# Linear attention on one Trainium2 core: sums of squares one pair later, value products between the last key transposes, inverse norms in two halves

## The chip, the cores and the metric

The kernel runs on one core of a Trainium2 chip. The metric is device time in microseconds (us) of one execution. A core has five engines that each run their own list of instructions in order and wait for one another through semaphores: TensorE (PE in the profile, its weight loads PEld), VectorE (DVE), ScalarE (ACT), GpSimd (POOL) and SyncE (SP). TensorE writes into PSUM, which has eight banks of 128 partitions by 512 fp32 numbers; the kernel addresses them as `bank(0)` to `bank(7)`.

## The reference

Eight sequences of 512 tokens and 128 features go through eight layers, each `x = x + layer(layernorm(x))`: attention, mixture of experts, attention, mixture of experts, linear attention, adapter experts, relative attention, adapter experts. The change touches the fifth, cut here to what is computed:

```python
def _l2norm(a):
    n = jnp.sqrt(jnp.sum(a * a, axis=-1, keepdims=True))
    return a / jnp.maximum(n, 1e-12)
keys    = _l2norm((x @ Wk) split into H=16 heads of DM=64)
values  =          x @ Wv  split likewise
queries = _l2norm( x @ Wq  split likewise)
beta = sigmoid(x @ Wbeta)                     # one number per token and head
decay = jnp.exp(jnp.minimum(log_decay, 0.0)) * mask      # mask: s >= t
kq = einsum('bhtd,bhsd->bhts', queries, keys) / sqrt(DM)
out = einsum('bhts,bhsd->bhtd', kq * decay, values) + beta[..., None] * values
return out @ Wout
```

Since `cum_log` only falls, `log_decay` is not negative wherever the mask is one, so `decay` is the mask. The kernel therefore needs, for every token, the masked scores within its own block of 128 tokens and the sum of the key-value products ("states") of the later blocks.

## The kernel before, in words

The program runs four turns of a hardware loop. A turn takes two sequences, a and b, through all layers; in the linear attention stage it works on sequence a and then on b, so the stage runs eight times (`lin(0)` and `lin(1)` in each turn). Nothing is scheduled by a tool: the order on each engine is the order of the code in `pe_lin` (TensorE), `act_lin` (ScalarE), `lin` (VectorE) and `pool_lin` (GpSimd), and counting semaphores tie them together.

One stage has these parts. A "pair" is a pair of heads, 128 rows of the transposed queries or keys; there are `NC2` = 8 of them, and `NT` = 4 blocks of 128 tokens.

- Pair loop (L1171 to L1183). For each pair TensorE makes the query product into bank 0 and the key product into bank 1 (L1174). ScalarE copies each out (L727) and squares the query copy (L732). TensorE then multiplies the squares with `pair_of`, which sums them per head (`sum_squares`, L1157, into bank 6). From the fifth pair on, TensorE also transposes key columns back to rows (`key_rows`, L1167, into banks 2 and 3 in turn); VectorE copies them out (L1657, semaphore `l_kr`), GpSimd squares them (L533), and VectorE sums the squares (L1650). In the sixth pair stands the transpose of the other sequence's normalized rows (`pe_norm`, L857, into bank 7; ScalarE copies it, semaphore `xnT_ok`).
- Tail. Key rows 4 to 7 follow, then a wait until all eight are copied out, since the eight value products (L1190) use the same banks 2 and 3. ScalarE copies values out (`value_rows`, L722, semaphore `l_vr`); after the second of them it waits for the sums of squares (L1662, `l_ssc`) and takes the square root of all norms, queries' and keys', with a table load ahead of it (L738).
- Inverse norms. VectorE refines the square roots and inverts them, eight dependent instructions over 128 x 128 numbers (L1668 to L1676; the last over the queries' half alone). `l_inv[:, 0]` is the queries' half, needed by `scale_out`; `l_inv[:, 1]` is the keys', needed by `scale_values`.
- Output loop over the pairs c. TensorE: `scores(c)` (L1201, banks 0 and 1), `states(c)` (L1214, banks 2 and 3), `outputs(c - 1)` (L1229 and L1233, banks 4 and 5), `transposes(c - 3)` (L1244). VectorE: `mask_scores(c)` (L1692), `scale_values(c + 2)` (L1682), `sum_states(c)` (L1700, L1701), `scale_out(c - 1)` (L1709). TensorE starts `scores(c)` when VectorE has masked the scores before.
- Output projection (L1260), and the add to x.

`fill(eng, bk, count)` (L848) issues `count` matmuls of constants, 128 x 512 in bf16, whose result nobody reads.

Of the kernel before, what the change touches and what calls it, by code (L numbers as in the profile page):

```python
# [29 lines left out]
ALU = mybir.AluOpType  # L30
# [57 lines left out]
def build(nc, a_x, a_wq, a_wk, a_wv, a_wo, b_wattn, b_wout, m_ws, m_bs, m_wg, m_wu, m_wd,  # L88
# [10 lines left out]
    with ExitStack() as ctx:  # L99
# [153 lines left out]
        def bank(n):  # L253
            return psum[:, n, :]
# [194 lines left out]
        def lin_call(n):  # L449
            return n + 8  # L450
# [263 lines left out]
        def act_lin(eng, n):  # L714
            eng.wait_ge(l_bz, n + 1)
            eng.activation(l_beta[:, :, :], bank(6)[:, 0:NT * H].rearrange("p (t h) -> p t h", t=NT),
                           ACT.Exp, scale=-1.0).then_inc(l_be, 1)

            def value_rows(i):
                eng.wait_ge(l_vp, NC2 * n + i + 1)  # L720
                half, t = i // NT, i % NT
                eng.activation(l_v[:, t, 512 * half:512 * half + 512], bank(2 + i % 2), ACT.Copy).then_inc(l_vr, 1)  # L722

            for i in range(2 * NC2):
                dst = (l_qT, l_kT)[i % 2][:, i // 2, :]
                eng.wait_ge(l_pq, 2 * NC2 * n + i + 1)
                eng.activation(dst, bank(i % 2), ACT.Copy).then_inc(l_qk, 1)  # L727
                if i % 2 == 0:
                    eng.wait_ge(l_qk, 2 * NC2 * n + i + 1)
                    if i >= 4:  # L730
                        eng.wait_ge(l_ss, NC2 * n + i // 2 - 1)
                    eng.activation(l_sq[:, i // 2 % 2, :], dst, ACT.Square).then_inc(l_sqr, 1)  # L732
                if i == NC2 + 3:
                    act_norm(eng, lin_call(n) + 1, 7)
            for i in range(2):
                value_rows(i)
            eng.wait_ge(l_ssc, n + 1)
            eng.activation(l_inv[:, :, :, :], l_ssum[:, :, :, :], ACT.Sqrt).then_inc(l_norm, 1)  # L738

            for i in range(2, NC2):  # L740
                value_rows(i)

            def columns(c):
                eng.wait_ge(l_oT, NC2 * n + c + 1)
                eng.activation(l_kT[:, c, :], bank(6 + c % 2), ACT.Copy).then_inc(l_oTs, 1)

            for c in range(NC2):
                eng.wait_ge(l_stp, NC2 * n + c + 1)
                if c >= 2:
                    eng.wait_ge(l_o, NC2 * n + c - 1)  # L750
                else:
                    eng.wait_ge(l_zero, n + 1)
                for r in range(2):
                    own = slice(DM * r, DM * r + DM)
                    i = eng.activation(l_st[own, c % 2, :, own],
                                       bank(2 + c % 2)[own, 0:(NT - 1) * P].rearrange("p (u d) -> p u d", d=P)[:, :, own],
                                       ACT.Copy)
                i.then_inc(l_sts, 1)
                if c >= 2:
                    columns(c - 2)  # L760
            columns(NC2 - 2)
            columns(NC2 - 1)
# [85 lines left out]
        def fill(eng, bk, count):  # L848

            moving = relT[:, :, :].rearrange("p a b -> p (a b)")[:, 0:T]  # L850
            for _ in range(count):
                eng.matmul(bank(bk), identb[:, :], moving, start=True, stop=True)  # L852
# [289 lines left out]
        def pe_lin(eng, n):  # L1142
# [28 lines left out]
            for i in range(2 * NC2):  # L1171
                if i >= 2:
                    eng.wait_ge(l_qk, 2 * NC2 * n + i - 1)
                eng.matmul(bank(i % 2), (wq_l, wk_l)[i % 2][:, P * (i // 2):P * (i // 2) + P], xnT[:, :],  # L1174
                           start=True, stop=True).then_inc(l_pq, 1)
                if i == NC2:
                    eng.wait_ge(x_done, 2 * lin_call(n))
                if i == NC2 + 2:
                    pe_norm(eng, lin_call(n) + 1, 7)
                if i >= NC2 and i % 2 == 1:  # L1180
                    key_rows((i - NC2) // 2)
                if i % 2 == 1:
                    sum_squares(i // 2)  # L1183
            for i in range(NT, 2 * NT):
                key_rows(i)
            eng.wait_ge(l_kr, NC2 * n + NC2)
            for i in range(NC2):
                if i >= 2:
                    eng.wait_ge(l_vr, NC2 * n + i - 1)
                eng.matmul(bank(2 + i % 2), xnT[:, P * (i % NT):P * (i % NT) + P],  # L1190
                           wv_l[:, 512 * (i // NT):512 * (i // NT) + 512],
                           start=True, stop=True).then_inc(l_vp, 1)

            def scores(c):
                if c >= 1:
# [10 lines left out]
            def states(c):  # L1206

                eng.wait_ge(l_vks, NC2 * n + c + 1)
                if c >= 2:
                    eng.wait_ge(l_sts, NC2 * n + c - 1)  # L1210
                else:
                    eng.wait_ge(l_vr, NC2 * n + NC2)
                for u in range(NT - 1):
                    m = eng.matmul(bank(2 + c % 2)[:, P * u:P * u + P], l_k[:, u + 1, P * c:P * c + P],  # L1214
                                   l_vk[:, u + 1, P * c:P * c + P], start=True, stop=True)
                m.then_inc(l_stp, 1)
# [229 lines left out]
        def _(eng):  # L1446
            steps = [0]

            def link(ins):

                steps[0] += 1
                ins.then_inc(step, 1)
                eng.wait_ge(step, steps[0])
# [186 lines left out]
            def lin(n):  # L1640
# [24 lines left out]
                eng.wait_ge(l_ssc, n + 1)  # L1665
                eng.wait_ge(l_ssk, NC2 * n + NC2)

                link(eng.tensor_scalar(l_inv[:, :, :, :], l_inv[:, :, :, :], 1e-18, None, ALU.max))  # L1668
                link(eng.reciprocal(l_rec[:, :, :, :], l_inv[:, :, :, :]))
                link(eng.tensor_tensor(l_rec[:, :, :, :], l_rec[:, :, :, :], l_ssum[:, :, :, :], ALU.mult))  # L1670
                link(eng.tensor_tensor(l_inv[:, :, :, :], l_inv[:, :, :, :], l_rec[:, :, :, :], ALU.add))
                link(eng.tensor_scalar(l_inv[:, :, :, :], l_inv[:, :, :, :], 0.5, None, ALU.mult))

                link(eng.tensor_scalar(l_inv[:, :, :, :], l_inv[:, :, :, :], 1e-12, None, ALU.max))
                link(eng.reciprocal(l_inv[:, :, :, :], l_inv[:, :, :, :]))
                link(eng.tensor_scalar(l_inv[:, 0, :, :], l_inv[:, 0, :, :], float(DM) ** -0.5, None, ALU.mult))  # L1676

                def scale_values(c):
                    eng.wait_ge(l_vr, NC2 * n + NT * (c // NT + 1))
# [23 lines left out]
                def scale_out(c):  # L1703
                    eng.wait_ge(l_o, NC2 * n + c + 1)
                    if c >= 2:
# [4 lines left out]
                                      l_inv[:, 0, :, 2 * c:2 * c + 2].unsqueeze(3).to_broadcast([P, NT, 2, DM]),  # L1710
                                      ALU.mult).then_inc(l_ts, 1)

                scale_values(0)
                scale_values(1)
                for c in range(NC2):
                    mask_scores(c)
                    if c + 2 < NC2:
                        scale_values(c + 2)
                    sum_states(c)
                    if c >= 1:  # L1720
                        scale_out(c - 1)
                scale_out(NC2 - 1)
# [199 lines left out]
```

## Time and profile before

| what | value |
|---|---|
| runs before | 4095.38, 4098.08 and 4087.43 us, median 4095.38 us |
| profiled execution | 4091.95 us, its span from first to last instruction 4090.1 us |
| busy: PE, PEld, DVE, ACT, POOL | 92%, 60%, 56%, 43%, 20% of the span |
| granted TensorE clock over the span | 0.987 of full speed |
| bytes moved from and to memory | 17.06 MB, mean 4 GB/s |

The busy share of TensorE is a mean over eight layers. Matmuls are pipelined and a matmul's record spans its whole flight, so records of one engine overlap and a busy TensorE need not work at its peak; how long a matmul holds the engine is read from the distance between the starts of neighbours. [...]

### The profile page before, as it was taken

The page shows a single profiled execution, that of the slowest core. Times are in us where ns is not written, and L with a number is a line of the kernel's source. Part 1 is how long each engine was busy: PE and PEld are TensorE (multiplying, and loading weights), DVE is VectorE, ACT ScalarE, POOL GpSimd, SP SyncE. Part 2 cuts the span into 40 slices and gives each one's busy share as a digit, 9 for nine tenths or more (in the row PEclk, how much of TensorE's full clock was granted, in tenths as well). Part 3 has the DMA queues.
Part 4 walks back from the last instruction along what each step waited for, and adds up shares of the span by engine and source line. Part 5 has one row for each costly group of instructions (what it writes and reads, how often), then busy time and mean ns, then how long its engine had stood idle before and what let it go on. Part 6 is the DMA issues. An engine that isn't in the chain of part 4 may idle for free.

```text
span 4090.1 us, 77061 instructions
## 1 busy us (share of the span) xinstructions
PE 3780.8 (92%) x30271; PEld 2454.3 (60%) x30383; DVE 2300.5 (56%) x7426; ACT 1747.3 (43%) x3560; POOL 812.0 (20%) x1373
## 2 busy tenths in 40 slices
PE   7999999988999999998899999999889999999988
PEld 3555567665555556766555556676655555667665
DVE  4546454677545545467654554546765455454776
ACT  3424333466332523346643252334664325233556
POOL 3102023321110302332011020233302102023330
PEclk9999999999999999999999999999999999999999
DMA  2000000000000000000000000000000000000000
GB/s 82 1 1 1 1 1 1 2 2 1 12 1 1 1 1 1 1 2 2 4 10 1 1 1 1 1 1 2 2 6 7 1 1 1 1 1 1 2 2 6
DMA packets 19694, 17.06 MB, mean 4 GB/s; under 512 B 2604, under 2 KB 18941, under 8 KB 19325
## 3 DMA queue, kind: packets, MB, share of 16 engines
q1 hardware_dynamic: 19325, 11.99, 1.0%
q8 instruction: 250, 4.10, 0.4%
q14 instruction: 119, 0.97, 0.1%
HBM read 9.89 MB, written 2.10 MB: 3 GB/s over the span
## 4 chain that ended last, share of the span: by engine, by line
PE 70%; DVE 11%; ACT 7%; POOL 7%; issue 4%; DVEq 0%; POOLq 0%; SPq 0%
PE banks L1120 8%; PE banks L1134 8%; PE banks L1130 8%; PE banks L975 7%; POOL work L520 4%; PE banks L1009 4%; PE banks L1022 4%; PE banks L954 3%; PE banks L1229 3%; PE banks L1364 2%; ACT work L806 2%; ACT work L800 2%; PE banks L852 2%; PE banks L1201 2%; PE banks L1174 2%
## 5 line engine op out<-in xcount | busy, mean ns | idle before, releaser
L1541 DVE CUSTOM_DVE_ANT_0 work<-banks,mask_row 128x512 f32<-128x512 f32 (+3 forms) x1024 | 446.5, 487 | 316.9 <-PE banks L975 313.4
L710 ACT ACTIVATE work<-banks 128x512 f32<-128x512 f32 (+1 forms) x384 | 226.9, 595 | 641.5 <-PE banks L1130 632.6
L685 ACT ACTIVATE work<-banks 128x384 f32<-128x384 f32 (+1 forms) x768 | 359.6, 533 | 311.2 <-PE banks L1009 310.8
L1009 PE MATMUL banks<-work 32*128 32x512 f32 (+3 forms) x2048 | 476.6, 473 | 2.8 <-DVE work L1550 2.8
L975 PE MATMUL banks<-work 32*128 32x512 f32 (+3 forms) x2048 | 468.5, 473 | 6.5 <-ACT work L671 6.5
L485 POOL TENSOR_SCALAR_AFFINE_SELECT work<-work 128x128 f32<-128x128 f32 (+1 forms) x768 | 249.2, 330 | 838.1 <-ACT work L685 817.2
L1630 DVE TENSOR_TENSOR work<-work,banks 128x512 f32<-128x512 f32 (+1 forms) x384 | 260.4, 685 | 271.0 <-PE banks L1134 271.0
L475 POOL TENSOR_TENSOR rstd<-rstd,half 128x4 f32<-128x4 f32 x64 | 64.5, 1008 | 1744.0 <-DVE rstd L1473 1744.0
L1120 PEld LDWEIGHTS banks<-wd,work 128*128 128x128 f32 (+1 forms) x3072 | 359.3, 191 | 49.1 <-issue 49.1
L1120 PE MATMUL banks<-wd,work 128*128 128x128 f32 (+1 forms) x3072 | 361.1, 274 | 0.0
L975 PEld LDWEIGHTS banks<-work 32*128 32x128 f32 x2048 | 249.2, 187 | 185.4 <-DVE work L1541 77.7
L800 ACT ACTIVATE work<-work 128x512 f32<-128x512 f32 (+3 forms) x512 | 244.6, 552 | 84.8 <-DVE work L1820 84.8
L1009 PEld LDWEIGHTS banks<-work 32*128 32x128 f32 x2048 | 236.0, 190 | 37.4 <-ACT work L685 13.4
L1804 DVE TENSOR_TENSOR work<-work,banks 128x512 f32<-128x512 f32 (+1 forms) x384 | 211.6, 592 | 71.4 <-PE banks L1338 50.6
L1364 PE MATMUL banks<-ident,work 128*128 128x128 f32 x1280 | 194.5, 283 | 46.6 <-ACT work L806 46.6
L1814 DVE CUSTOM_DVE_ANT_0 work<-banks,mask_row 128x512 f32<-128x512 f32 (+3 forms) x512 | 223.9, 485 | 18.8 <-PE banks L1349 18.8
L806 ACT ACTIVATE work<-banks 128x512 f32<-128x512 f32 (+1 forms) x384 | 187.1, 522 | 80.8 <-PE banks L1364 75.8
L1022 PE MATMUL banks<-work,values 128*32 128x512 f32 (+3 forms) x2048 | 182.9, 452 | 32.9 <-POOL work L485 32.9
L852 PE MATMUL banks<-relT,identb 128*128 128x512 bf16 x752 | 190.1, 386 | 14.8 <-issue 6.2
L1315 PEld LDWEIGHTS banks<-work,relT 128*128 128x128 bf16 x6144 | 186.8, 98 | 24.6 <-DVE work L496 11.8
L1134 PE MATMUL banks<-xnT_b,wu 128*128 128x512 f32 (+1 forms) x384 | 196.6, 594 | 3.1 <-DVE work L1630 3.1
L1315 PE MATMUL banks<-work,relT 128*128 128x64 bf16 x6144 | 189.7, 193 | 9.4 <-DVE work L496 8.8
(315 smaller groups left out, 6663.3 us busy)
## 6 DMA issues: line engine op xcount, KB each, us to landing
wg<-in_L_ffn_Wg_dram SPq DMA_DIRECT2D x1, 1376.0 KB
wu<-in_L_ffn_Wu_dram SPq DMA_DIRECT2D x1, 1376.0 KB
x_a<-in_L_attn_a_x_dram SPq DMA_DIRECT2D x4, 256.0 KB, 2.9
x_b<-in_L_attn_a_x_dram SPq DMA_DIRECT2D x4, 256.0 KB, 2.9
wd<-in_L_ffn_Wd_dram SPq DMA_DIRECT2D x2, 512.0 KB
out_dram<-x_a SPq DMA_DIRECT2D x4, 256.0 KB, 2.3
out_dram<-x_b SPq DMA_DIRECT2D x4, 256.0 KB, 2.5
wk_l<-in_L_attn_a_Wk_dram SPq DMA_DIRECT2D x1, 512.0 KB, 6.3
```

Source lines behind the costliest of these rows:

```text
L685: eng.activation(prob4[:, g % 2, hh, C_AT[j]:C_AT[j] + C_N[j]], bank(column_bank(c))[:, 0:C_N[j]], ACT.Exp).then_inc(s_exp, 1)
L800: eng.activation(v, v, ACT.Exp, bias=r_neg_max[:, h % RING, t:t + 1]).then_inc(r_p, 1)
L852: eng.matmul(bank(bk), identb[:, :], moving, start=True, stop=True)
L975: m = eng.matmul(bank(row_bank(("row", k)))[:, col:col + N], q4[own, g % NG, P * t:P * t + P], k4[own, g % NG, 0:N], start=True, stop=True)
L1009: m = eng.matmul(bank(column_bank(c))[:, col:col + N], k4[own, g % NG, P * s:P * s + P], q4[own, g % NG, P * s:T], start=True, stop=True)
L1022: m = eng.matmul(bank(6 + g % 2)[32 * hh:32 * hh + 32, P * s:T], val_row[:, s, BELOW * h:BELOW * h + 32], prob4[:, g % 2, hh, C_COL[s]:C_C ...
L1120: m = eng.matmul(bank(4 + e % 2)[:, P * t:P * t + P], hidden[0:w, e % 2, j, P * t:P * t + P], wd[0:w, e, j, :], start=(j == 0), stop=(j == ...
L1130: eng.matmul(bank(i % 2)[0:w, :], wg[:, e, f0:f0 + w], xnT[:, :], start=True, stop=True).then_inc(m_g, 1)
L1134: eng.matmul(bank(2 + i % 2)[0:w, :], wu[:, e, f0:f0 + w], xnT[:, :], start=True, stop=True).then_inc(m_u, 1)
L1315: m = eng.matmul(bank(k % 4)[:, 64 * (q % 8):64 * (q % 8) + 64], relT[:, rp, first:first + P], q_masked[c % 2][:, qp, q % IC, :], start=(g ...
L1364: m = eng.transpose(bank(5 + k % 2)[:, P * (b - first):P * (b - first) + P], r_prob[:, h % RING, ROW_AT[t] + P * s:ROW_AT[t] + P * s + P], ...
L1541: m = eng.tensor_tensor_reduce(out=summed[:, k % 2, col:col + N], in0=bank(bk)[:, col:col + N], in1=mask_row[:, T - N:T], scale=1.0, scala ...
```

## The change: what it does

In the pair loop the sums of squares of pair p are issued after the key product of pair p + 1; those of the last pair come after the fifth key rows. The value products move to banks 4 and 5 and stand between key rows 4 to 7, with no wait for the key rows' copies; that wait moves to the first two `states`. ScalarE takes five values out before the square root, three after it. Fourteen fills into bank 7 stand between the last value product and the first scores, behind a wait for `xnT_ok`, which ScalarE has signalled since the pair loop. VectorE's inverse norms become a function of the half: keys first, and the queries' after the first `sum_states`.

```diff
@@ act_lin
-                eng.activation(l_v[:, t, 512 * half:512 * half + 512], bank(2 + i % 2), ACT.Copy).then_inc(l_vr, 1)
+                eng.activation(l_v[:, t, 512 * half:512 * half + 512], bank(4 + i % 2), ACT.Copy).then_inc(l_vr, 1)
...
-            for i in range(2):
+            for i in range(5):
                 value_rows(i)
             eng.wait_ge(l_ssc, n + 1)
             eng.activation(l_inv[:, :, :, :], l_ssum[:, :, :, :], ACT.Sqrt).then_inc(l_norm, 1)
-            for i in range(2, NC2):
+            for i in range(5, NC2):
                 value_rows(i)
@@ pe_lin
-                if i % 2 == 1:
-                    sum_squares(i // 2)
-            for i in range(NT, 2 * NT):
-                key_rows(i)
-            eng.wait_ge(l_kr, NC2 * n + NC2)
+                if i % 2 == 1 and i >= 3:
+                    sum_squares(i // 2 - 1)
             for i in range(NC2):
+                if i < NT:
+                    key_rows(NT + i)
+                if i == 0:
+                    sum_squares(NC2 - 1)
                 if i >= 2:
                     eng.wait_ge(l_vr, NC2 * n + i - 1)
-                eng.matmul(bank(2 + i % 2), xnT[:, P * (i % NT):P * (i % NT) + P],
+                eng.matmul(bank(4 + i % 2), xnT[:, P * (i % NT):P * (i % NT) + P],
...
+            eng.wait_ge(xnT_ok, lin_call(n) + 2)
+            fill(eng, 7, 14)
@@ pe_lin, states(c), c < 2
                     eng.wait_ge(l_vr, NC2 * n + NC2)
+                    eng.wait_ge(l_kr, NC2 * n + NC2)
@@ lin
-                link(eng.tensor_scalar(l_inv[:, :, :, :], l_inv[:, :, :, :], 1e-18, None, ALU.max))
-                link(eng.reciprocal(l_rec[:, :, :, :], l_inv[:, :, :, :]))
...
+                def inverse_norms(w):
+                    own = l_inv[:, w, :, :]
+                    link(eng.tensor_scalar(own, own, 1e-18, None, ALU.max))
+                    link(eng.reciprocal(l_rec[:, w, :, :], own))
...
+                inverse_norms(1)
                 scale_values(0)
                 scale_values(1)
                 for c in range(NC2):
...
                     sum_states(c)
+                    if c == 0:
+                        inverse_norms(0)
```

TensorE at the start of the pair loop of `lin(0)`, before and then after (`wq_l` makes queries, `wk_l` keys, `pair_of` the sums of squares, each of these as four matmuls):

```order
L1174 MATMUL banks<-xnT_a,wq_l 128x512
L1174 MATMUL banks<-xnT_a,wk_l 128x512
L1157 MATMUL banks<-pair_of,work 128x2 x4
L1174 MATMUL banks<-xnT_a,wq_l 128x512
L1174 MATMUL banks<-xnT_a,wk_l 128x512
```

```order
L1174 MATMUL banks<-xnT_a,wq_l 128x512
L1174 MATMUL banks<-xnT_a,wk_l 128x512
L1174 MATMUL banks<-xnT_a,wq_l 128x512
L1174 MATMUL banks<-xnT_a,wk_l 128x512
L1157 MATMUL banks<-pair_of,work 128x2 x4
```

Two more products now stand between a pair's squares and the matmuls that sum them.

TensorE from the last pair to the scores, before and then after (`ident` transposes key rows, `wv_l` makes values, `relT,identb` are fills; L1201 are scores, L1214 states):

```order
L1174 MATMUL banks<-xnT_a,wk_l 128x512
L1167 MATMUL banks<-ident,work 128x128 x4
L1157 MATMUL banks<-pair_of,work 128x2 x4
L1167 MATMUL banks<-ident,work 128x128 x16
L1190 MATMUL banks<-wv_l,xnT_a 128x512 x8
L1201 MATMUL banks<-work 128x128 x8
L1214 MATMUL banks<-work 128x128 x3
```

```order
L1167 MATMUL banks<-ident,work 128x128 x4
L1157 MATMUL banks<-pair_of,work 128x2 x4
L1167 MATMUL banks<-ident,work 128x128 x4
L1157 MATMUL banks<-pair_of,work 128x2 x4
L1191 MATMUL banks<-wv_l,xnT_a 128x512
L1167 MATMUL banks<-ident,work 128x128 x4
L1191 MATMUL banks<-wv_l,xnT_a 128x512
L1167 MATMUL banks<-ident,work 128x128 x4
L1191 MATMUL banks<-wv_l,xnT_a 128x512
L1167 MATMUL banks<-ident,work 128x128 x4
L1191 MATMUL banks<-wv_l,xnT_a 128x512 x5
L852 MATMUL banks<-relT,identb 128x512 x14
```

The value products, eight in a row behind all key rows before, now alternate with the last key rows, and the fills stand ahead of the scores.

VectorE in the first round of the output loop, from the third `scale_values` to the second `mask_scores` (`keep_ge` is the mask), before and then after (line numbers have shifted by eight):

```order
L1682 TENSOR_TENSOR work<-work 128x4x128
L1700 TENSOR_TENSOR work<-work 128x128
L1701 TENSOR_TENSOR work<-work 128x128
L1692 TENSOR_TENSOR work<-banks,keep_ge 128x512 x2
L1682 TENSOR_TENSOR work<-work 128x4x128
```

```order
L1690 TENSOR_TENSOR work<-work 128x4x128
L1708 TENSOR_TENSOR work<-work 128x128
L1709 TENSOR_TENSOR work<-work 128x128
L1676 TENSOR_SCALAR work<-work 128x64
L1677 RECIPROCAL work<-work 128x64
L1678 TENSOR_TENSOR work<-work 128x64
L1679 TENSOR_TENSOR work<-work 128x64
L1680 TENSOR_SCALAR work<-work 128x64
L1681 TENSOR_SCALAR work<-work 128x64
L1682 RECIPROCAL work<-work 128x64
L1684 TENSOR_SCALAR work<-work 128x64
L1700 TENSOR_TENSOR work<-banks,keep_ge 128x512 x2
```

Eight instructions on the queries' half now stand ahead of the second masking.

## Rows read from the trace of the kernel before

**Rows 1.** The page's chain that ended last: share of the span by engine.
```profile
PE 70%; DVE 11%; ACT 7%; POOL 7%; issue 4%; DVEq 0%; POOLq 0%; SPq 0%
```

**Rows 2.** Busy time by windows: lin(0)'s, lin(1)'s values; stretch: us, engines, PEclk, DMA.
```profile
583.70:592.20 8.50, 7.50 (x16) 2.54 (x16) 5.36 (x12) 5.55 (x9) 1.04 (x1) 1.00 0.00 0
...
676.80:685.00 8.20, 7.81 (x14) 2.93 (x14) 4.14 (x10) 4.75 (x8) 1.04 (x1) 0.79 0.00 0
```

**Rows 3.** Timeline, first pair: start, us, engine, line, operation [idle before <-releaser].
```profile
551.61 1.10 PE L1174 MATMUL banks<-xnT_a,wq_l 128*128 128x512 f32 x2
...
552.75 0.60 ACT L727 ACTIVATE work<-banks 128x512 f32<-128x512 f32 x1 [0.73 <-PE banks L1174]
...
553.38 0.63 ACT L732 ACTIVATE work<-work 128x512 f32<-128x512 f32 x1
...
554.07 1.05 PE L1157 MATMUL banks<-pair_of,work 128*128 128x2 f32 x8 [0.49 <-ACT work L732]
...
554.98 1.10 PE L1174 MATMUL banks<-xnT_a,wq_l 128*128 128x512 f32 x2
```

**Rows 4.** Timeline of the tail of lin(0).
```profile
582.98 0.68 DVE L1657 COPY work<-banks 128x512 f32<-128x512 f32 x1
...
585.41 0.21 DVE L1662 COPY work<-banks 128x64 f32<-128x64 f32 x1
...
586.35 1.28 ACT L738 ACT_TABLE_LOAD   x1
...
587.64 0.31 ACT L738 ACTIVATE work<-work 128x128 f32<-128x128 f32 x1
...
588.49 3.80 PE L1190 MATMUL banks<-wv_l,xnT_a 128*128 128x512 f32 x8 [0.98 <-ACT work L722]
...
592.22 1.16 PE L1201 MATMUL banks<-work 64*128 64x128 f32 x16
```

**Rows 5.** Timeline of lin(1): its first query product and its first scores.
```profile
644.71 1.10 PE L1174 MATMUL banks<-xnT_b,wq_l 128*128 128x512 f32 x2
...
686.31 1.16 PE L1201 MATMUL banks<-work 64*128 64x128 f32 x16
```

**Rows 6.** Timeline of the sixth pair of lin(0), where TensorE does not wait.
```profile
568.45 1.10 PE L1174 MATMUL banks<-xnT_a,wq_l 128*128 128x512 f32 x2
...
569.39 0.60 PE L857 MATMUL banks<-ident,xn_b 128*128 128x128 f32 x4
...
569.83 1.02 PE L1174 MATMUL banks<-xnT_a,wk_l 128*128 128x512 f32 x2
...
570.69 0.60 PE L1167 MATMUL banks<-ident,work 128*128 128x128 f32 x4
...
571.12 0.95 PE L1157 MATMUL banks<-pair_of,work 128*128 128x2 f32 x8
571.33 0.69 DVE L1657 COPY work<-banks 128x512 f32<-128x512 f32 x1 [3.12 <-PE banks L1167]
...
571.94 1.10 PE L1174 MATMUL banks<-xnT_a,wq_l 128*128 128x512 f32 x2
```

**Rows 7.** Timeline, fills in the adapter stage that follows.
```profile
742.64 2.54 PE L852 MATMUL banks<-relT,identb 128*128 128x512 bf16 x11
```

**Rows 8.** Timeline, VectorE instructions over 64 and over 128 elements.
```profile
552.52 0.55 DVE L1643 RECIPROCAL work<-work 128x64 f32<-128x64 f32 x1
...
587.99 0.23 DVE L1668 TENSOR_SCALAR work<-work 128x128 f32<-128x128 f32 x1 [2.36 <-ACT work L738]
...
591.39 0.20 DVE L1676 TENSOR_SCALAR work<-work 128x64 f32<-128x64 f32 x1
...
742.90 0.21 DVE L1740 TENSOR_TENSOR work<-work 128x64 f32<-128x64 f32 x1
```

**Rows 9.** Timeline, second maskings and third scores of lin(0).
```profile
596.57 1.28 DVE L1692 TENSOR_TENSOR work<-banks,keep_ge 128x512 f32<-128x512 f32 x2
...
599.32 1.16 PE L1201 MATMUL banks<-work 64*128 64x128 f32 x16
```

More of the change, by code:

```diff
@@ L1666, in lin @@
                 eng.wait_ge(l_ssk, NC2 * n + NC2)
-                link(eng.tensor_scalar(l_inv[:, :, :, :], l_inv[:, :, :, :], 1e-18, None, ALU.max))
-                link(eng.reciprocal(l_rec[:, :, :, :], l_inv[:, :, :, :]))
[L1670 to L1676, printed above, removed]
+                def inverse_norms(w):
+                    own = l_inv[:, w, :, :]
+                    link(eng.tensor_scalar(own, own, 1e-18, None, ALU.max))
+                    link(eng.reciprocal(l_rec[:, w, :, :], own))
+                    link(eng.tensor_tensor(l_rec[:, w, :, :], l_rec[:, w, :, :], l_ssum[:, w, :, :], ALU.mult))
+                    link(eng.tensor_tensor(own, own, l_rec[:, w, :, :], ALU.add))
+                    link(eng.tensor_scalar(own, own, 0.5, None, ALU.mult))
+                    link(eng.tensor_scalar(own, own, 1e-12, None, ALU.max))
+                    link(eng.reciprocal(own, own))
+                    if w == 0:
+                        link(eng.tensor_scalar(own, own, float(DM) ** -0.5, None, ALU.mult))
                 def scale_values(c):
```

## The prediction

> **What bounds the kernel now.** I read the page's chain of waits first: 70% of the span runs over TensorE [rows 1]. A stage therefore shortens by what TensorE's own list shortens, waits included, and work of another engine counts only where TensorE stands waiting for it. The windows over the linear attention stage come next, to find such places, and then the timeline inside them. A stage has three.
>
> First, every pair of the pair loop. The reader is to follow one round: the query product starts at 551.61, ScalarE's copy of it at 552.75, the square at 553.38; the sums of squares start at 554.07 after 0.49 us of idle time that ended with the square, and the next query product starts at 554.98 [rows 3]. A round is 554.98 - 551.61 = 3.37 us: copy and square lie on TensorE's path, since `sum_squares` stands right behind the products that feed it and blocks the list.
>
> Second, the tail. Behind the last key rows TensorE waits for VectorE's copies, then for value copies that stand behind the square root: 0.98 us ahead of the second run of values [rows 4]. The scores start at 592.22, which is 40.61 after the stage's first query product.
>
> Third, the same tail in `lin(1)`: 686.31 - 644.71 = 41.60 [rows 5]. The windows say why it is longer: over the values the granted clock is 1.00 in `lin(0)` and 0.79 over 8.2 us in `lin(1)` [rows 2], so some 0.21 x 8.2 x 2 = 3.4 us passed at 1.2 instead of 2.4 GHz, behind an engine that had been waiting.
>
> **The change, part by part.** I lay TensorE's new list out from t = 0, the first query product. The prices are distances between starts in the sixth pair, where it does not wait [rows 6]: query product 569.39 - 568.45 = 0.94, transposes of rows 569.83 - 569.39 = 0.44, key product 570.69 - 569.83 = 0.86, key rows 571.12 - 570.69 = 0.43, sums of squares 571.94 - 571.12 = 0.82.
>
> *Sums a pair later.* They now find their square done, so a pair costs its instructions: 0.94 + 0.86 + 0.82 = 2.62, with key rows 3.05, in the sixth pair 3.49 as before. Pair 1 has no sums: 1.80. In pair 2 the key product waits for the first key copy, which on ScalarE ends at 553.38 - 551.61 + 0.63 + 0.60 = 3.0 [rows 3]; it could start at 2.74, so 0.3 us are lost once and the third pair starts at 3.0 + 0.86 + 0.82 = 4.7. Pairs 3 and 4 bring t = 9.9, pairs 5, 7 and 8 with key rows and pair 6 add 3 x 3.05 + 3.49: t = 22.6, against 8 x 3.37 = 27.0. Is ScalarE late next? It has two copies and a square per pair, 0.60 + 0.63 + 0.60 = 1.83 of 2.62, and the copy that the next key product needs ends some 0.6 us before it. TensorE is the bound.
>
> *Values between key rows.* Key rows 4, the last sums, value, key rows 5, value, key rows 6, value: 0.43 + 0.82 + 0.94 + 0.43 + 0.86 + 0.43 + 0.86 = 4.8, so the last key rows start at t = 27.3. VectorE's copy begins 571.33 - 570.69 = 0.64 later [rows 6], and from the start of that copy to the end of the copied sums it takes 585.41 + 0.21 - 582.98 = 2.64 [rows 4]: t = 30.6. ScalarE has its five values out by then (the fifth product starts at 28.6, its copy ends 1.14 + 0.60 later at 30.3), loads the table in 1.29 and begins the root at t = 31.9. Before, it began at 587.64 - 551.61 = 36.0. The other banks need no new wait: outputs, which use banks 4 and 5, follow all values on TensorE's list. Of the two waits added, that for `l_kr` is met at t = 28.8 and that for `xnT_ok` since the pair loop; nothing queues behind them.
>
> *Fills.* The last value product needs the sixth value's copy, which stands behind the root. Root to product is 588.49 - 587.64 = 0.85 [rows 4], so it starts at t = 32.8 and ends its turn at 33.7. Fourteen fills cost 2.54 / 11 = 0.23 each at most, the end of the last one's flight included [rows 7]; I take 3.0 and hold 3.2 as the upper end. The scores start at t = 36.7. At half the clock the fills would take 6.
>
> *Keys' norms ahead.* The keys' half is seven instructions: three TENSOR_SCALAR at 0.20, two RECIPROCAL at 0.55, two TENSOR_TENSOR at 0.21 [rows 8], each with 0.03 to the next, 2.3 in all against 591.39 + 0.23 - 587.99 = 3.6 before. With two scalings of some 1.3 VectorE is through at t = 32.2 + 2.3 + 1.3 = 35.8. It does not matter: the masking needs scores that start at 36.7. So this cut is hidden by the fills, and VectorE waits.
>
> *Queries' norms later.* They cost four TENSOR_SCALAR, two RECIPROCAL, two TENSOR_TENSOR: 4 x 0.23 + 2 x 0.58 + 2 x 0.24 = 2.6 us ahead of the second masking. Behind that masking `scores(2)` are queued on TensorE, and behind them everything else. Before, the masking ended at 596.57 + 1.28 = 597.85 and these scores started at 599.32 [rows 9], when TensorE was free: 1.47 us of cover. The rest, 2.6 - 1.47 = 1.1, is on the path. From there a round is bound by TensorE again, and VectorE catches up. The ends: 0 if the first maskings come earlier relative to TensorE, 2.6 if they have no cover.
>
> Here a rule of the Trainium skill speaks against the change. First the rows: 128 elements in 0.23, 64 in 0.20 [rows 8], so half the work saves 0.03 of such an instruction. The skill's page "VectorE: DVE Perf Modes", section "The TRN2 errata — SBUF-src ops pay a fixed extra latency per instruction", says that the cost sits between instructions, so one big operation pays it once and many small ones each time; the trace agrees, 0.20 of 0.23. From its 58 cycles at 0.96 GHz I estimate 0.06 us for each of the seven added instructions, 0.4 us a stage; by the rows the two halves take 2.3 + 2.6 = 4.9 against 3.6, 1.3 more. The sum goes by the rows and holds only the part that TensorE waits for.
>
> **Sum.** `lin(0)`: 40.6 - 36.7 = 3.9 earlier at the first scores, less 1.1, 2.8. `lin(1)`: 41.6 - 36.7 = 4.9, less 1.1, 3.8, which takes the low clock there as gone: TensorE is dense from the pair loop to the first scores but for one gap of some 1.5 us behind the seventh value. Per turn 6.5, four turns 26 us. The profiled execution took 4091.95 (span 4090.1 and 1.9 around it); it would take 4066. It lies 3.4 under the median of the runs, 4095.38, so the median forecast is 4095.4 - 26 = 4069.
>
> **Rivals.**
> - *The clock falls in the new tail.* For: it did so in `lin(1)` behind gaps of this kind [rows 2], and the gap ahead of the last value remains. Against: products and fills on both sides. If 3.4 us of fills run at half the clock, 1.7 us are lost; in one to all of the two stages of a turn that is 7 to 14 us: 4076 to 4083.
> - *The queries' norms have no cover.* If `scores(2)` wait the full 2.6, each stage loses 1.5 more, 12 us: 4081. For: TensorE's list is shorter now. Against: masking and scores keep their distance in the first round, since the fills hold both.
> - *The queries' norms cost nothing.* Then 8 x 1.1 = 9 us more: 4060.
> - *The pair loop doesn't shorten:* another wait takes the square's place, ScalarE's or a bank's. Then the tail must pay alone: 4.4 us fewer a stage, 35 us, so 4095.4 + 9 = 4104 at worst, and 4095 if the wait falls halfway into the saving and the clock is won. Against it speaks that sixth pair, which runs without a wait.
> - *Slower: the fills hold the list at half the clock.* One mechanism: TensorE's clock falls behind the gap before the last value, the fourteen fills take 6 instead of 3 and the first rounds of scores start slow, another 1.7. That is 4.7 a stage, 38 us against 26: 4107. It decides from a loss of 3.3 a stage. Against: TensorE is busy for 31 us ahead of that gap. The skill's page "TensorE: Matmul & The Clock Gate", section "Why this matters for your kernels", asks for short gaps between bursts and would see the fills as the remedy, not the cause; the 0.79 of `lin(1)` agrees that gaps cost clock.
>
> **How the numbers follow.** Chances: forecast 0.62, clock in the tail 0.15, no cover 0.07, no cost 0.09, pair loop unchanged 0.04, slower 0.03. A measurement of this kernel can't tell less than 0.3%, 12 us, from no change: faster means below 4083. The forecast, no cover and no cost are below it, the clock in the tail too but for its worst end: faster 0.88, same 0.09, slower 0.03. The runs before spread by about 5 us to each side; the forecast's own range is 4062 to 4077, and with the neighbours' ends, 4060 less 4 and 4081 plus 4, the range is 4056 to 4085.
>
> **What would show it.** Right: rounds of 2.6 us in the pair loop with no idle ahead of the sums; the root at 31.9 and the first scores at 36.7 after the first query product; VectorE idle ahead of its first masking; 1.1 us of TensorE idle ahead of the third scores, ended by VectorE; the clock 1.00 over the values of `lin(1)`. Wrong: rounds still above 3 us; a clock below 1 over the fills; the third scores waiting 2.6 or nothing.

## The result and the profile after

| what | before | after |
|---|---|---|
| median of the runs (range) | 4096.73 us (4087.43 to 4098.85, 4 runs) | 4067.2 us (4062.16 to 4069.61, 4 runs) |
| ratio, 95% interval | | 0.9931 [0.9913, 0.9949] |
| profiled execution, span | 4091.95, 4090.1 | 4069.61, 4067.7 |
| a stage of the first turn, `lin(0)` / `lin(1)` | 93.10 / 94.09 | 90.19 / 90.19 |

The changed kernel is faster by 0.7%; the forecast was 4069. The medians differ by 29.5 us and the two profiled executions by 22.3, so the forecast saving of 26 lies between the two. The stage `lin(0)` is counted from its first query product to that of `lin(1)`, and `lin(1)` to the same distance behind its last output product. What follows is read from the profiled execution of after.

The page's chain of waits, the row that answers to [rows 1]:

```profile
PE 71%; DVE 12%; POOL 7%; ACT 6%; issue 4%; DVEq 0%; SPq 0%; POOLq 0%
```

TensorE still sets the time. The timeline of TensorE at the start of the pair loop of `lin(0)` (columns: start, us, engine, line, operation, tiles, idle time before it and what ended it; neighbours of one line are merged, and an fp32 product leaves two records) answers to [rows 3]:

```profile
552.77 1.11 PE L1174 MATMUL banks<-xnT_a,wq_l 128*128 128x512 f32 x2
...
554.57 1.12 PE L1174 MATMUL banks<-xnT_a,wq_l 128*128 128x512 f32 x2
555.71 1.12 PE L1174 MATMUL banks<-xnT_a,wk_l 128*128 128x512 f32 x2
556.67 0.95 PE L1157 MATMUL banks<-pair_of,work 128*128 128x2 f32 x8
557.48 1.10 PE L1174 MATMUL banks<-xnT_a,wq_l 128*128 128x512 f32 x2
558.42 1.02 PE L1174 MATMUL banks<-xnT_a,wk_l 128*128 128x512 f32 x2
559.28 0.95 PE L1157 MATMUL banks<-pair_of,work 128*128 128x2 f32 x8
560.09 1.11 PE L1174 MATMUL banks<-xnT_a,wq_l 128*128 128x512 f32 x2
```

No row of sums has idle time ahead of it, and a round is 560.09 - 557.48 = 2.61 us instead of 3.37. In the second pair the key product starts 555.71 - 554.57 = 1.14 behind the query product instead of 0.94: the small wait for the first key copy.

The timeline of the tail of `lin(0)`, all engines, answers to [rows 4]:

```profile
580.79 0.69 DVE L1662 COPY work<-banks 128x512 f32<-128x512 f32 x1
...
582.51 0.60 ACT L722 ACTIVATE work<-banks 128x512 f32<-128x512 f32 x1 [0.26 <-PE banks L1191]
...
583.12 1.28 ACT L738 ACT_TABLE_LOAD   x1
583.24 0.21 DVE L1667 COPY work<-banks 128x64 f32<-128x64 f32 x1
...
584.42 0.31 ACT L738 ACTIVATE work<-work 128x128 f32<-128x128 f32 x1
...
585.26 1.13 PE L1191 MATMUL banks<-wv_l,xnT_a 128*128 128x512 f32 x2 [0.98 <-ACT work L722]
...
586.44 2.97 PE L852 MATMUL banks<-relT,identb 128*128 128x512 bf16 x13
...
589.34 1.16 PE L1205 MATMUL banks<-work 64*128 64x128 f32 x16
590.53 1.29 DVE L1700 TENSOR_TENSOR work<-banks,keep_ge 128x512 f32<-128x512 f32 x2 [2.10 <-PE banks L1205]
```

The root begins 584.42 - 552.77 = 31.65 after the first query product (36.03 before), the scores at 36.57 (40.61 before). VectorE then has waited 2.10 us for scores: TensorE is held by the fills, of which the record has 13 of 14. The second masking and the third scores, which answer to [rows 9]:

```profile
596.22 1.29 DVE L1700 TENSOR_TENSOR work<-banks,keep_ge 128x512 f32<-128x512 f32 x2
...
597.56 1.16 PE L1205 MATMUL banks<-work 64*128 64x128 f32 x16 [1.12 <-DVE work L1700]
```

Here TensorE waits 1.12 us for the masking that stands behind the queries' norms. Last, the busy time by windows over the same stretches as [rows 2], `lin(0)` and then `lin(1)` (stretch, length, busy time and count on PE, PEld, DVE, ACT, POOL, granted clock, DMA):

```profile
583.30:592.30 9.00, 7.46 (x46) 3.96 (x48) 5.35 (x14) 3.63 (x7) 2.37 (x2) 1.00 0.00 0
...
672.00:682.00 10.00, 8.53 (x43) 3.98 (x42) 5.79 (x15) 4.59 (x9) 3.16 (x3) 1.00 0.00 0
```

The 0.79 of `lin(1)` is gone.

### The profile page after: what moved, and what is told of

The parts are those of the page before. It is cut to its first block, busy times and chain, and to the rows that moved or that the text cites. A ratio compares the mean times of both kernels' runs of the same rounds, so it can differ in the third digit from the quotient of the medians.

```text
span 4067.7 us, 77341 instructions
## 1 busy us (share of the span) xinstructions
PE 3784.3 (93%) x30375; PEld 2467.7 (61%) x30495; DVE 2307.1 (57%) x7482; ACT 1747.4 (43%) x3560; POOL 819.2 (20%) x1373
## 4 chain that ended last, share of the span: by engine, by line
PE 71%; DVE 12%; POOL 7%; ACT 6%; issue 4%; DVEq 0%; SPq 0%; POOLq 0%
PE banks L1120 8%; PE banks L1134 8%; PE banks L1130 8%; PE banks L975 7%; POOL work L520 4%; PE banks L1009 4%; PE banks L1022 4%; PE banks L954 3%; PE banks L1174 3%; PE banks L852 2%; PE banks L1234 2%; PE banks L1369 2%; ACT work L806 2%; ACT work L800 2%; DVE work L1815 2%
## 5 line engine op out<-in xcount | busy, mean ns | idle before, releaser
L852 PE MATMUL banks<-relT,identb 128*128 128x512 bf16 x856 | 214.3, 386 | 14.8 <-issue 5.8
L1130 PE MATMUL banks<-xnT_a,wg 128*128 128x512 f32 (+1 forms) x384 | 200.7, 605 | 0.0
```

What stands on the lines that cost most here:

```text
L1130: eng.matmul(bank(i % 2)[0:w, :], wg[:, e, f0:f0 + w], xnT[:, :], start=True, stop=True).then_inc(m_g, 1)
```

## The experiments

Theory A: the whole gain comes from the sums of squares that stand a pair later; the rest of the change costs time, the fills one for one since TensorE's list has to pass them, and the queries' norms by what TensorE waits ahead of the third scores. The rivals were that the fills hold the clock up and so pay for themselves, that the split of the norms or the values among the key rows bring part of the gain, and that what an edit saves at one place is given back at the next wait. All times in the table's last four columns are from a stage's first query product in `lin(0)` of the first turn of the profiled execution.

| kernel | median us (range) | ratio to before, 95% | stage | root | 1st scores | 1st masking | 3rd scores |
|---|---|---|---|---|---|---|---|
| before | 4096.73 | | 93.10 | 36.03 | 40.61 | 41.80 | 47.71 |
| after | 4067.2 | 0.9931 [0.9913, 0.9949] | 90.19 | 31.65 | 36.57 | 37.76 | 44.79 |
| e1_sums_later | 4057.14 (4055.98 to 4058.22) | 0.9909 [0.9892, 0.9925] | 88.71 | 31.63 | 36.21 | 37.40 | 43.31 |
| e2_norms_split | 4103.1 (4095.85 to 4110.5) | 1.0023 [1.0013, 1.0033] | 95.89 | 37.71 | 42.29 | 43.48 | 50.50 |
| e3_no_fill | 4055.99 (4055.47 to 4059.19) | 0.9907 [0.9891, 0.9924] | 88.66 | 31.66 | 33.56 | 35.59 | 43.27 |
| e4_norms_round1 | 4060.07 (4054.2 to 4062.12) | 0.991 [0.9894, 0.9927] | 89.09 | 31.65 | 36.58 | 37.77 | 43.60 |
| e5_values_behind | 4076.02 (4073.91 to 4077.35) | 0.9948 [0.9932, 0.9965] | 90.90 | 32.36 | 37.28 | 38.47 | 45.50 |
| e6_no_fill_round1 | 4054.37 (4049.48 to 4056.24) | 0.9896 [0.9879, 0.9912] | 87.57 | 31.65 | 33.56 | 35.59 | 42.08 |
| e7_fill28 | 4091.89 (4085.21 to 4096.31) | 0.9986 [0.9976, 0.9995] | 93.22 | 31.65 | 39.60 | 40.79 | 47.82 |
| e8_four_values | 4040.96 (4035.11 to 4046.95) | 0.9865 [0.9848, 0.9881] | 86.71 | 30.79 | 33.56 | 34.75 | 41.22 |
| e9_norms_whole | 4053.4 (4049.99 to 4058.52) | 0.9894 [0.9877, 0.991] | 88.67 | 30.79 | 33.56 | 35.98 | 43.27 |

Each ratio is taken against runs of before made beside it (medians 4093.91 us for e1 to e4, 4097.09 for e5 to e8, 4094.84 for e9), so the medians of different rows compare only to some 3 us. The intervals of e1, e3, e4 and e5 overlap that of after; between these kernels the stage decides, which in after takes 90.18 to 90.20 us in `lin(0)` of all four turns.

### The sums a pair later, alone

The kernel before, with this edit and nothing else:

```diff
-                if i % 2 == 1:
-                    sum_squares(i // 2)
+                if i % 2 == 1 and i >= 3:
+                    sum_squares(i // 2 - 1)
             for i in range(NT, 2 * NT):
                 key_rows(i)
+                if i == NT:
+                    sum_squares(NC2 - 1)
```

> The kernel before with one part alone: the sums of squares a pair later. Theory A (the pair loop carries the gain, the other parts give part of it back): rounds of 2.62 us, the root some 4.4 us earlier in a stage, the first scores 36.2 us after the first query product instead of 40.6 in lin(0), nothing lost at the third scores: 4.4 x 8 = 35 us, 4097 - 35 = 4062, that is faster than the full change (4067). Theory B (the parts pay together, and the tail's new order and fills carry their share): less than the full change, about 4075 or more, above all if the granted clock still falls over the values of lin(1) and stays low longer.

It ran at 4057.14, 36.8 under the runs of before beside it, where theory A had 35, and its stage is 1.5 us shorter than that of the whole change. Its timeline of the tail of `lin(0)`, whose first query product is at 551.57:

```profile
581.91 1.28 ACT L738 ACT_TABLE_LOAD   x1
583.20 0.31 ACT L738 ACTIVATE work<-work 128x128 f32<-128x128 f32 x1
...
584.05 3.80 PE L1192 MATMUL banks<-wv_l,xnT_a 128*128 128x512 f32 x8 [0.98 <-ACT work L722]
...
587.78 1.16 PE L1203 MATMUL banks<-work 64*128 64x128 f32 x16
```

The root begins at 31.63, as in after, though the values still stand behind all the key rows. From the root to the first scores e1 takes 36.21 - 31.63 = 4.58 over its last four values; after takes 4.92 over its last value and the fills. So the one edit to the pair loop brings 93.10 - 88.71 = 4.4 us a stage in `lin(0)`, 5.4 in `lin(1)`. The windows over the gap and the last values of `lin(1)`, and then of `lin(0)`:

```profile
671.10:677.00 5.90, 4.92 (x18) 1.79 (x18) 4.47 (x10) 4.28 (x8) 0.27 (x1) 1.00 0.00 0
581.90:587.80 5.90, 4.92 (x13) 1.59 (x12) 3.98 (x10) 4.36 (x7) 0.00 (x0) 1.00 0.00 0
```

The clock stayed up in both without a single fill.

### The split of the norms, alone

The kernel before, with the keys' half ahead and the queries' half behind the first `sum_states`, as in the change:

```diff
+                inverse_norms(1)
                 scale_values(0)
...
                     sum_states(c)
+                    if c == 0:
+                        inverse_norms(0)
```

> The kernel before with the split of the inverse norms alone. Theory A: the first masking waits for scores anyway, so the shorter first half buys at most the 0.5 us that VectorE idles, i.e. nothing, and the queries' half ahead of the second masking puts 1.1 us on TensorE's path: 8 x 1.1 = 9 us slower, 4106. Theory B (VectorE's chain of inverse norms bounds the tail): 1.3 us earlier per stage, 8 x (1.3 - 1.1), about 4095, or 4086 if the second masking is covered.

It ran at 4103.1, slower by 0.23% [0.13%, 0.33%], 9.2 us over the runs of before beside it. Where the clock was up, in `lin(0)` of the other three turns, a stage took 94.2 against 93.10, the 1.1 us that theory A gives. In the first turn `lin(0)` took 95.9; the windows from the last sums to the values of `lin(0)` and of `lin(1)` tell why:

```profile
575.70:585.70 10.00, 6.81 (x17) 2.73 (x16) 5.45 (x11) 2.87 (x5) 4.16 (x4) 0.83 0.00 0
...
671.60:681.00 9.40, 6.71 (x17) 2.80 (x16) 5.39 (x10) 2.38 (x3) 4.16 (x4) 0.82 0.00 0
```

The fall that before has in `lin(1)` alone now comes in both stages of this turn. The split brings nothing of the gain on the kernel before.

### The fills left out

The changed kernel without these lines:

```diff
-            eng.wait_ge(xnT_ok, lin_call(n) + 2)
-            fill(eng, 7, 14)
```

> The changed kernel without its fourteen fills. Theory A (the fills stand on the path and the clock would hold without them): first scores 33.7 instead of 36.6 us after the first query product; the first masking then waits for VectorE's own chain and starts at about 35.8 instead of 37.8, 2.0 us earlier a stage: 4067 - 16 = 4051. Theory B (the fills pay for the clock): the granted clock falls over the first rounds of the output loop, 1.7 us per stage and fall at half speed, so 4051 to 4065, and above 4067 if it falls for two stretches in each stage.

4055.99, about 11 us under after, where theory A had 4051. The windows over the gap, the last values and the first scores of `lin(0)`:

```profile
583.00:588.30 5.30, 3.15 (x24) 2.01 (x24) 4.63 (x12) 2.60 (x7) 1.66 (x2) 1.00 0.00 0
```

The clock is 1.00 over all eight stages. So the rival is wrong: the clock needs no fills here. The scores start 3.0 earlier, but the third scores only 1.52 (the stage too). The timeline (first query product at 551.43) shows where the other half went:

```profile
584.99 1.16 PE L1203 MATMUL banks<-work 64*128 64x128 f32 x16
...
586.64 2.37 POOL L539 TENSOR_TENSOR work<-work 128x512 f32<-128x512 f32 x2 [5.38 <-DVE work L1688]
587.02 1.28 DVE L1698 TENSOR_TENSOR work<-banks,keep_ge 128x512 f32<-128x512 f32 x2
588.22 1.34 DVE L1688 TENSOR_TENSOR work<-work 128x512 f32<-128x512 f32 x1
...
594.70 1.16 PE L1203 MATMUL banks<-work 64*128 64x128 f32 x16 [1.12 <-DVE work L1698]
```

The masking comes 2.17 earlier instead of 3.0, because VectorE's norms, hidden by the fills before, are now what it waits for: this was the cover of the prediction. And the third scaling takes 1.34 us where it takes 0.68 in a round in which GpSimd is idle; its own queue carries that to the second masking, and so to the third scores, which still wait 1.12. 8 x 1.52 = 12 us a launch are what the stages save.

### The queries' norms a round later

The changed kernel with:

```diff
-                    if c == 0:
+                    if c == 1:
                         inverse_norms(0)
```

> The changed kernel with the queries' inverse norms one round later, after the second sum of states instead of the first. Theory A: the 1.12 us of TensorE idle time ahead of the third scores goes, and VectorE has them done just before the fourth scores: 8 x 1.1 = 9 us, 4058. Theory B (the delay only moves to the next round, since VectorE has no slack there): the idle time turns up ahead of the fourth scores, 4067 within 3 us.

4060.07, 7 us under after. The timeline of `lin(0)`, first query product at 554.67, from the first of the moved instructions on:

```profile
597.84 0.19 DVE L1676 TENSOR_SCALAR work<-work 128x64 f32<-128x64 f32 x1
598.27 1.16 PE L1205 MATMUL banks<-work 64*128 64x128 f32 x16
...
602.63 1.16 PE L1205 MATMUL banks<-work 64*128 64x128 f32 x16
```

The third scores start at 43.60 instead of 44.79 with no wait for VectorE, and the fourth 4.36 behind them, the distance that they also have in after (49.15 - 44.79). The norms are not waited for in the next round either: there VectorE has the time. The stage is 1.1 shorter, 8 x 1.1 = 9 of which the medians show 7. The 1.1 us were the price of the place, not of the split.

### The values behind all key rows

The changed kernel with the values in banks 4 and 5 as they are, but behind the key rows:

```diff
             for i in range(NC2):
-                if i < NT:
-                    key_rows(NT + i)
-                if i == 0:
-                    sum_squares(NC2 - 1)
...
+            for i in range(NT, 2 * NT):
+                key_rows(i)
+                if i == NT:
+                    sum_squares(NC2 - 1)
+            for i in range(NC2):
```

> The changed kernel with the value products behind all key rows again, in banks 4 and 5, everything else as changed. Theory A (interleaving lets ScalarE empty values while the key rows run, so the five copies ahead of the root are out in time): without it the fifth copy ends at about t = 31 and the root starts near t = 32.3 instead of 31.65 after the first query product, 0.6 us later a stage: 4067 + 5 = 4072. Theory B (interleaving holds up the key rows and with them the sums that the root needs): the root starts near 30.8, 0.8 earlier: 4067 - 7 = 4060.

4076.02, 9 us over after; the stage is 0.7 longer, 8 x 0.7 = 6 of the 9. The rest lies outside the stage: from one adapter layer to the next, over the relative attention that no edit touches, the four turns of e5 take 274.7, 275.4, 275.4 and 274.8 us, those of after 273.7 each. ScalarE's timeline in `lin(0)`, first query product at 551.77:

```profile
582.22 0.60 ACT L722 ACTIVATE work<-banks 128x512 f32<-128x512 f32 x1 [0.36 <-PE banks L1191]
582.83 1.28 ACT L738 ACT_TABLE_LOAD   x1
584.13 0.31 ACT L738 ACTIVATE work<-work 128x128 f32<-128x128 f32 x1
```

The load stands behind the fifth value's copy, which comes later, so the root is at 32.36 instead of 31.65. With five values ahead of the root, standing between the key rows is worth 0.7; e1 reaches the same root with the values behind the key rows and two of them ahead of it.

### Twice the fills

```diff
-            fill(eng, 7, 14)
+            fill(eng, 7, 28)
```

> The changed kernel with 28 fills instead of 14. Theory A (fills lie on the path one for one): 14 more at 0.21 us are 3.0 us a stage, 24 us: 4067 + 24 = 4091, back to within 5 us of the kernel before. Theory B (part of them is covered by VectorE's chain or buys clock): 4075 or less.

4091.89, 24.7 us over after. The timeline of `lin(0)`, first query product at 553.79 (one record of the 28 is missing):

```profile
587.47 5.99 PE L852 MATMUL banks<-relT,identb 128*128 128x512 bf16 x27
...
593.39 1.16 PE L1205 MATMUL banks<-work 64*128 64x128 f32 x16
```

39.60 - 36.57 = 3.03 us more a stage, 0.22 a fill, and 8 x 3.03 = 24.2. Behind the point where VectorE's norms are done, every fill is on the path.

### No fills and the queries' norms a round later

Both edits of e3 and e4 together, on the changed kernel:

```diff
-            eng.wait_ge(xnT_ok, lin_call(n) + 2)
-            fill(eng, 7, 14)
...
-                    if c == 0:
+                    if c == 1:
                         inverse_norms(0)
```

> The changed kernel without fills and with the queries' inverse norms one round later. Theory A: the two gains add up: 4056 (without fills) less 8 x 1.1 = 9, 4047, and the granted clock holds over the tail. Theory B: without fills VectorE is the bound of the first rounds, so its 2.6 us of queries' norms only move and stop the fourth scores: 4056 within 3.

4054.37 instead of the 4047 of theory A. The stage did shorten by 88.66 - 87.57 = 1.09 against e3, and it is 88.71 - 87.57 = 1.1 shorter than that of e1: so much the values among the key rows and the keys' half ahead bring, once the two costs beside them are out. Much of the 8 x 1.09 = 9 us a launch was lost outside the stage. The first `lin(0)` of the profiled execution begins 553.78 - 551.43 = 2.35 later than in e3, though the layers ahead of it are the same in both, and another layer takes longer. The windows over 20 us in the relative attention of the first turn, e3 first:

```profile
870.00:890.00 20.00, 16.19 (x185) 10.15 (x186) 11.26 (x17) 5.83 (x12) 2.03 (x1) 1.00 0.01 2
```

and e6:

```profile
870.00:890.00 20.00, 16.19 (x122) 9.31 (x124) 9.43 (x14) 5.31 (x10) 2.03 (x1) 0.91 0.00 1
```

No edit touches that layer; from one adapter layer to the next the four turns take 275.4, 274.7, 275.4 and 275.4 us in e6, and in e3 273.8 three times and then 274.7, some 5 us a launch between the two. Why the clock falls there is left open. That the stage ahead got shorter is not enough: in e8, whose stage is shorter still, all four turns take 273.8.

### The root after four values

e6 with one edit more on ScalarE:

```diff
-            for i in range(5):
+            for i in range(4):
                 value_rows(i)
...
-            for i in range(5, NC2):
+            for i in range(4, NC2):
```

> The changed kernel without fills, with the queries' inverse norms one round later, and with four value copies ahead of the square root instead of five. The trace of the changed kernel shows the table load starting when the fifth copy ends, 0.3 us before the sums are there. Theory A (the fifth copy delays the load): the root starts 0.8 us earlier, the first masking about as much, since VectorE's chain starts with the root: 8 x 0.8 = 6 us under the kernel without the four-value step, about 4041. Theory B (the seventh and eighth value products, which then both stand behind the root, hold the scores back by 0.9): no difference, 4047 within 3.

4040.96, as theory A had it, though in part by luck: A took 6 us off a 4047 that e6 missed by 7. Of the 13 us between e6 and e8 the stages give 8 x 0.86 = 7; the rest lies outside the stage, where e6 lost time and e8 did not. The timeline of `lin(0)`, first query product at 551.61:

```profile
580.50 0.60 ACT L722 ACTIVATE work<-banks 128x512 f32<-128x512 f32 x1 [0.70 <-PE banks L1191]
581.11 1.28 ACT L738 ACT_TABLE_LOAD   x1
582.08 0.22 DVE L1665 COPY work<-banks 128x64 f32<-128x64 f32 x1
582.40 0.31 ACT L738 ACTIVATE work<-work 128x128 f32<-128x128 f32 x1
...
586.36 1.29 DVE L1698 TENSOR_TENSOR work<-banks,keep_ge 128x512 f32<-128x512 f32 x2
```

The table load now runs while the last sums are copied out: it starts 1.19 ahead of the copied sums' end (582.30), so the root starts 0.10 behind them, 0.86 earlier than in e6, and the first masking 0.84 earlier. This is the fastest version: 1.35% [1.19%, 1.52%] under before, and its interval lies wholly below that of after.

### The norms whole again

e8 with the eight instructions over both halves, as before, ahead of the first scaling:

```diff
-                inverse_norms(1)
+                link(eng.tensor_scalar(l_inv[:, :, :, :], l_inv[:, :, :, :], 1e-18, None, ALU.max))
+                link(eng.reciprocal(l_rec[:, :, :, :], l_inv[:, :, :, :]))
...
                     sum_states(c)
-                    if c == 1:
-                        inverse_norms(0)
```

> The four-value kernel without fills, with the inverse norms whole again as in the kernel before (both halves ahead of the first value scaling). Theory A (with the fills gone, VectorE's chain bounds the first masking, so the split is worth its cut there): the first masking starts 1.3 us later, 36.0 instead of 34.75 after the first query product, the third scores near 42.0 instead of 41.2, 0.8 a stage: 4041 + 6 = 4047. Theory B (the split only moves work on VectorE, and the 1.3 are taken back where the queries' half stands now): stage length and time as with the split, 4041 within 3.

4053.4, 12 us over e8 where theory A had 6. The first masking comes 1.23 later, as A said. But the windows over the values and over the first rounds of scores in `lin(0)` show more:

```profile
583.20:589.80 6.60, 4.01 (x26) 2.39 (x26) 5.90 (x13) 3.20 (x8) 1.70 (x2) 1.00 0.00 0
589.80:593.20 3.40, 3.39 (x23) 3.17 (x24) 3.37 (x5) 0.00 (x0) 1.72 (x2) 0.52 0.00 0
```

and the timeline has the second scores, 1.98 long instead of 1.16:

```profile
589.81 1.98 PE L1203 MATMUL banks<-work 64*128 64x128 f32 x16 [0.86 <-DVE work L1695]
```

TensorE runs at the lower level over 3.4 us of scores and states. In e8, with the shorter wait for the masking, the same rounds show 1.00:

```profile
587.70:592.80 5.10, 4.57 (x44) 4.24 (x44) 5.00 (x10) 0.84 (x3) 1.68 (x2) 1.00 0.01 3
```

This fall stands in seven of e9's eight stages. In the other one, `lin(0)` of the fourth turn, TensorE waits the same 0.86 us and the clock stays up; the window there that answers to the second one above:

```profile
3614.30:3617.70 3.40, 2.84 (x30) 2.56 (x30) 3.37 (x5) 0.65 (x2) 1.71 (x2) 1.00 0.00 0
```

That stage takes 87.87 us, 1.16 more than in e8, where theory A had 0.8; the fall adds another 0.8 in the seven others. So the split is worth its place once the fills are gone: it cuts the wait ahead of the first masking, 1.16 a stage at the full clock. That the longer wait makes the clock fall is not shown: that one stage has the wait without the fall, and so do all stages of e3 and e6, where TensorE waits 0.86 ahead of the second scores as well.

## Why the prediction was right, point by point

- *The path.* Right, if the waits are counted in: e4, e6 and e7 changed the stage by what they took out of TensorE's waits or put into its list. e3 took 3.0 us out of the list and got 1.5, since waits for VectorE grew by the other half.
- *Sums a pair later.* Right in mechanism and size: 2.61 for 2.62 a round, a wait of 0.2 in the second pair for 0.3. e1 shows that this alone brings 4.4 a stage in `lin(0)`, more than the 2.91 that the full change keeps.
- *Values between key rows, five ahead of the root.* The root came at 31.65 for 31.9. The order in the tail was not quite right: the load was placed behind the copied sums, and it started at 583.12, when the fifth value's copy was done and 0.33 before those sums were out. What it waits behind is ScalarE's own list; e8 moves that list and gains 0.86, and e5, where the fifth value comes later, loses 0.7.
- *Fills.* Right: 3.0 for 3.0 ahead of the first scores (36.57 against 33.56 in e3), at the full clock. e7 confirms it for fills beyond the fourteen, which cost the stage as much. Without the fourteen, in e3, the stage gets only 1.5 shorter, since VectorE's chain behind them is late next; that is their net price, a figure that the prediction didn't give.
- *Keys' norms ahead.* Right: hidden, with VectorE idle for 2.10 ahead of its first masking.
- *Queries' norms later.* Right: 1.12 of idle time on TensorE for 1.1. e2 has the same 1.1 on the kernel before. The rivals "no cover" (2.6) and "no cost" (0) are both out, and e4 shows that one round later "no cost" would have been true.
- *The clock in `lin(1)`.* Right: 1.00. The reason given, that the list is dense from the pair loop to the scores but for one gap, does not carry so far: e1 has no fills, waits 1.78 ahead of its first values of `lin(1)` and 0.98 ahead of the last, and shows 1.00 as well. The one gap is 0.98 in after, for 1.5. The fills are not what won the clock back: the edit to the pair loop alone does it, and what in it does so was not tried.
- *The sum.* Stages give 2.91 and 3.90 (2.8 and 3.8 forecast), 6.8 a turn and 27 in all. The profiled executions differ by less, 22.3: the first `lin(0)` starts 1.16 later in after, and the third turn's remainder, from the end of `lin(1)` to the next `lin(0)`, is 3.5 longer (830.4 against 826.9). The windows over the remainder of before's second and third turn and of after's third:

```profile
1755.75:2585.78 830.03, 772.98 (x6340) 483.38 (x6366) 484.47 (x1665) 374.20 (x768) 139.89 (x279) 0.99 0.01 3
2772.82:3599.75 826.93, 769.65 (x6341) 481.26 (x6366) 484.64 (x1665) 374.10 (x768) 139.86 (x279) 0.99 0.01 3
...
2753.82:3584.23 830.41, 773.12 (x6341) 483.99 (x6366) 485.06 (x1665) 374.19 (x768) 139.86 (x279) 0.99 0.01 3
```

The odd one is before's third turn: the other remainders of both kernels take 829.9 to 830.4. TensorE's products are the same there and busy for 3.3 us less, so most of the 3.5 is time that this one turn of before happened to gain, not a cost of the change. The prediction had no term for layers that the change leaves alone; over the traces of all eleven kernels such a remainder takes 826.9 to 832.9 us.

## What to carry to other kernels

When an engine's list has a short instruction that waits for another engine's answer to the product just issued, put other products between them: that moved 0.76 us off the path in each of the first rounds here, less in the rounds that hold more products, 4.4 us a stage in all, and was worth more than the rest of the change. Then take each remaining edit out again by itself: here the fills cost 1.5 us a stage and the place of the queries' norms 1.1, more than the values and the keys' half brought. Before an instruction is moved later, look which round of the consumer has spare time: one round decided between 1.1 us and nothing.

## What the runs showed of the hardware beyond that

- The load of the square root's table starts as soon as ScalarE's list reaches it, not when the root's operand is there: 583.12 for sums that end at 583.45 in after, 581.11 for 582.30 in e8. A value copy fewer ahead of it hides it.
- VectorE's scaling of 128 x 512 fp32 numbers, which reads and writes SBUF, takes as long as GpSimd's products over the same kind of tiles still run, and then 0.55 us: in e3 it starts 0.79 ahead of GpSimd's end (586.64 + 2.37 = 589.01) and takes 1.34 = 0.79 + 0.55, in e1 it starts 0.21 ahead of it and takes 0.76. The masking beside it, which reads PSUM, takes its usual 1.28. That GpSimd causes it was read from their overlap and not tried by itself.
- The granted clock of a layer differed between kernels, and between turns of one kernel, where no edit touches the layer: e6 took 275.4 us in three turns and 274.7 in one over the relative attention, where after and e8 take 273.7 to 273.8. The second scores, which in e8 run at 1.00, lost the clock for 3.4 us in seven stages of e9 and kept it in the eighth. What decides it was not found.
